# Eight products of TensorE moved in front of the count they stood behind

### What is the reference?

```python
support = input @ weight
mask = (adj != 0).astype(support.dtype)
rank = jnp.cumsum(mask, axis=1)
deg = rank[:, -1:]
k = jnp.minimum(deg, float(MAX_NEIGH))          # MAX_NEIGH = 100
pos = rank - (deg - k)
w = mask * jnp.where(pos > 0, DECAY ** (k - pos), 0.0)   # DECAY = 0.5
out = w @ support + bias
...
x = _layernorm(x + out)
```

### Which lines change?

For steps 124 to 130 the product of step s - 2 is issued in front of count s, and product 129 in front of count 131. Products 130 and 131 stay behind the last count. Nothing else moves.

```diff
     LAG = 2
+    AHEAD = STEPS - 8
...
             for s in range(1, STEPS - 1):
+                if s >= AHEAD:
+                    product(s - LAG)
                 count(s)
                 if s == TURN0:
                     turn(0)
-                if s >= LAG:
+                if LAG <= s < AHEAD:
                     product(s - LAG)
                 if RES0 <= s < RES0 + RES_STEP * CH and (s - RES0) % RES_STEP == 0:
                     residual((s - RES0) // RES_STEP)
+            product(STEPS - 3)
             count(STEPS - 1)
-            product(STEPS - 3)
             product(STEPS - 2)
             product(STEPS - 1)
             turn(1)
```

### Where does the old version spend its time?

One profiled execution on the slowest core, in us unless ns is written; L12 is line 12 of the kernel. 1 busy time (PEld: TensorE's weight loads), 2 busy tenths in 40 slices (PEclk: granted clock), 3 DMA queues, 4 the chain that ended last, 5 costly groups with the idle time before them and its releaser, 6 DMA issues.

```text
span 179.6 us, 3650 instructions
## 1 busy us (share of the span) xinstructions
PE 164.6 (92%) x1400; PEld 84.0 (47%) x1400; DVE 147.7 (82%) x248; ACT 152.1 (85%) x155; POOL 13.6 (8%) x35
## 2 busy tenths in 40 slices
PE   7979889993999999999999999999999999999940
PEld 2746334531435445555555555544445555554420
DVE  4896998964988778898898898887789998988872
ACT  3579775954569959999999999998889999999962
POOL 6000000000000000000000000000000891000040
PEclk9999999999699999999999999999999999999995
DMA  5999999999989989999999999999999999997014
GB/s 189 430 445 416 442 420 471 436 383 460 453 365 464 460 360 431 402 434 425 423 431 427 427 427 423 431 423 423 416 420 422 416 425 405 411 407 311 12 58 175
DMA packets 7215, 70.02 MB, mean 390 GB/s; under 512 B 800, under 2 KB 800, under 8 KB 3360
## 3 DMA queue, kind: packets, MB, share of 16 engines
q1 hardware_dynamic: 7056, 69.55, 92.4%
q10 hardware_dynamic: 144, 0.26, 0.4%
HBM read 68.76 MB, written 1.05 MB: 389 GB/s over the span
## 4 chain that ended last, share of the span: by engine, by line
PE 32%; DMA 31%; ACT 24%; DVE 7%; issue 1%; SPq 1%; DVEq 0%
DMA adj_sb<-in_adj_dram 31%; ACT weights L382 24%; PE sums L319 18%; PE bits L300 12%; DVE marks L441 4%; PE sums L280 2%; DVE ss L506 1%; DVE marks L449 1%; PE sums L329 1%; SPq L202 1%; DVE y L513 0%; ACT sq L399 0%; DVEq L104 0%; SPq L196 0%; SPq L197 0%
## 5 line engine op out<-in xcount | busy, mean ns | idle before, releaser
L382 ACT ACTIVATE weights<-bits,start 128x1024 int16<-128x1024 f32 x128 | 138.3, 1110 | 16.0 <-PE bits L300 15.6
L319 PE MATMUL sums<-weights,parts 128*64 128x512 bf16 x792 | 108.5, 382 | 0.0
L300 PE MATMUL bits<-marks,rule 128*64 128x512 bf16 x528 | 80.3, 384 | 6.7 <-DVE marks L449 5.4
L441 DVE TENSOR_SCALAR marks<-adj_sb 128x2048 bf16<-128x2048 f32 (+1 forms) x69 | 77.8, 1127 | 8.3 <-DMA adj_sb<-in_adj_dram 7.8
L319 PEld LDWEIGHTS sums<-weights,parts 128*64 128x64 bf16 x792 | 46.2, 111 | 40.2 <-issue 1.4
L449 DVE TENSOR_SCALAR marks<-weights 1x1024 int16<-1x1024 int16 x127 | 50.2, 418 | 15.1 <-ACT weights L382 7.8
L300 PEld LDWEIGHTS bits<-marks,rule 128*64 128x64 bf16 x528 | 29.4, 111 | 42.2 <-DVE marks L449 13.2
L256 POOL TENSOR_TENSOR sq<-sq 128x256 f32<-128x256 f32 (+5 forms) x6 | 5.3, 880 | 135.9 <-ACT sq L399 135.5
L280 PE MATMUL sums<-xT_sb,centre 128*64 128x512 f32 x16 | 8.0, 1088 | 0.0
L371 ACT ACTIVATE support<-sums,scale 128x512 f32<-128x512 f32 x4 | 2.7, 687 | 4.4 <-PE sums L274 4.4
L335 PE MATMUL bits<-warm 128*128 128x512 bf16 x12 | 4.1, 512 | 1.2 <-DVE warm L481 1.2
(11 more groups left out here) (54 smaller groups left out, 30.0 us busy)
## 6 DMA issues: line engine op xcount, KB each, us to landing
adj_sb<-in_adj_dram SPq DMA_DIRECT2D x16, 2048.0 KB, 18.5
adj_sb<-in_adj_dram SPq DMA_DIRECT2D x4, 4096.0 KB, 17.9
adj_sb<-in_adj_dram SPq DMA_DIRECT2D x10, 1024.0 KB, 21.0
adj_sb<-in_adj_dram SPq DMA_DIRECT2D x11, 512.0 KB, 20.0
out_dram<-y SPq DMA_DIRECT2D x3, 256.0 KB, 2.1
xT_sb<-in_xwb_dram SPq DMA_DIRECT2D x1, 571.5 KB, 5.5
xT_sb<-in_xwb_dram SPq DMA_DIRECT2D x1, 526.0 KB, 3.7
last_sb<-in_adj_last_dram SPq DMA_DIRECT2D x1, 512.0 KB, 4.5
```

The source lines that it names most:

```text
L300: last = mm(bits[rows, s % 2, lo:lo + H], rule[:, rows], marks[s // 2 % MRING][:, m:m + H], start=True, stop=True)
L319: last = mm(sums[h * D:(h + 1) * D, c], parts[:, k, u, a], w[:, h * H:(h + 1) * H], start=(b == NB - 1 and a == 0), stop=(b == 0 and a == ...
L382: nc.scalar.activation(weights[s % WRING][:, 0:width], bits[:, s % 2, 0:width], ACT.Relu, bias=b0[:, 0:1]).then_inc(weighed, 1)
L441: v.tensor_scalar(marks[s // 2 % MRING][:, lo:lo + size * C], adj_sb[:, slot:slot + size].rearrange("p s e -> p (s e)"), 0.0, None, ALU.no ...
```

### What were the times without the change?

| | before |
|---|---|
| time, median of 3 runs | 181.61 us (181.52 to 181.73) |
| time of the profiled execution | 181.62 us, span 179.6 us |
| PE busy | 164.6 us (92%) |
| ACT busy | 152.1 us (85%) |
| DVE busy | 147.7 us (82%) |
| weighing, 128 x 1024 | 1110 ns mean, x128 |
| count's matmuls | 80.3 us, x528; idle before them 6.7 us |
| product's matmuls | 108.5 us, x792; idle before them 0.0 us |

### What happened to the run time?

Run time went up by 0.52%.

| | before | after |
|---|---|---|
| time, median of 6 runs, same chip | 181.72 us | 182.56 us (182.41 to 182.62) |
| span of the profiled execution | 179.6 us | 180.6 us |
| ratio after to before | | 1.0052 (95% interval 1.0040 to 1.0063) |

The kernel became slower by 0.52%; 0.0052 x 181.72 us is 0.94 us (the two medians lie 0.84 us apart). The lost time lies between product 121, behind which the first moved product stands, and the transposes. Read in the chains of waits, this stretch is 160.02 to 171.08 us before and 160.10 to 172.13 us after, 11.06 against 12.03 us: 0.97 us more. The granted TensorE clock is 1.00 from 140 to 172 us in both kernels, so it isn't the cause.

What follows compares the result with a forecast made beforehand. It took the loop of weighing, product, count, weighing between ScalarE and PE as the bound, 1.22 us a step against PE's 1.08; the transposes move from 171.08 to 171.65, 0.57 us, forecast 182.15 us, range 181.6 to 182.6.

Steps and rivals of the forecast that it cites:

- the last term of the sum: Behind the last count: products 130 and 131, with a short wait for VectorE's half, 170.26 to 171.65 us, given 1.39 us.
- that loop: Weighing s, product s, count s + 2, weighing s + 2: 1.11 + about 0.05 + 0.65 + 0.64 = 2.45 us for two steps.
- The entry: At the first moved product: count 124 starts one product (0.65 us) later, at 161.15 instead of 160.50 us.
- Where PE first waits for VectorE's marks: Kernel before: from step 127 on PE idles 0.37 to 0.47 us before each count, one step in 1.23 to 1.26 us.
- The pace of the loop: From count 125 on each pair of steps takes 2.44 us, where PE alone needed 1.08 us a step.
- the prediction's walk: Count by count from 124 (161.15 us) to 131, which starts near 169.55 and ends near 169.98 us, before near 169.14.
- VectorE's marks would be there before the last count: At count 131, starting near 169.55 us: VectorE's marks are there by then, so no wait for them.
- The way to a faster kernel: Overlap makes the loop cheaper than VectorE's pace, count 131 stays, the shorter pile brings 0.4 us: 181.2 us; faster, chance 0.12.

### Why the prediction had the direction right and the size too small

Put in front was: slower by about 0.54 us (182.15 us; the steps of its own sum give 0.57, 182.18), because a product that waits for weighing s and stands in front of count s + 2 lengthens the loop of weighing, product, count, weighing to 2.44 us for two steps (its terms add up to 2.45). Measured was 0.94 us by the ratio of 1.0052, and 0.97 us more in the trace between the first moved product and the transposes. The mechanism was right; what failed is the last term of the sum, the two products behind the last count, given 1.39 us and measured at 1.65.

The main cause is that loop. In the kernel after, PE waits for ScalarE in front of a product (0.61 and 0.29 us alternately) and ScalarE for PE in front of every second weighing (0.29 us), and the chain repeats 1.12 us weighing, 0.84 us product, 0.45 us count and 0.06 us of issue: 2.48 us from one turn to the next for two steps, 1.24 a step. Before, PE started a count every 1.08 us up to step 127. The other orders show that this sets the time. With the new order for the last four steps alone, where VectorE's marks set a pace of about 1.24 us anyway, the stretch to the transposes was 0.33 us longer than before. With the new order for 24 steps instead of 8 the stretch to the transposes was 3.54 us longer than before instead of 0.97, 0.16 us for each further step, which is 1.24 - 1.08; the time rose from 181.52 to 185.04 us (ratio 1.0164, 1.0113 to 1.0215). So of the 0.97 us, 0.64 are the loop's pace over four steps, and 0.33 are paid once: the one product more that PE does ahead of the first moved count, less what the shorter pile behind the last count gives back. With the weighings of steps 122 to 130 cut to half their columns (0.69 us each; the other half is left out) the changed order took 181.52 us and the old order 181.48 us: nothing was left of the loss. The part paid once went too: 0.43 of the 0.65 us of that product were taken up where the counts had idled for VectorE's marks, the rest behind the last count.

Point by point:

- The entry: count 124 was to come one product later, 0.65 us. Right, 0.66 us.
- Where PE first waits for VectorE's marks in the kernel before: step 127 was said. Count 127 still started 1.08 us behind count 126 (163.74 behind 162.66); count 128 is the first that came late (164.87). The sum does not rest on this.
- The pace of the loop: 2.44 us a pair was walked, 2.48 us measured. With the entry this came to 0.13 us up to count 131 (10.25 us from count 123 to count 131, 10.12 in the prediction's walk).
- That VectorE's marks would be there before the last count: right. The last carry ended at 168.91 us and the count started at 169.75 with no wait for it.
- The end: this is the term that was sized wrong most, and the step that failed. From the start of product 130 to the transposes 1.39 us were given: two products at the pace of a row, 0.65 us each, and 0.09 us of wait. Measured were 1.65 us (170.48 to 172.13). Of the 0.26 us, 0.17 are the end of the last product, 0.04 a longer wait for the half that VectorE weighs, and 0.05 a last product that takes longer behind that wait.
- Together, 0.13 + 0.26 us, with 0.02 us between the last count and product 130, make up, to 0.01 us, the 0.40 us between the predicted shift of the transposes, 0.57 us, and the measured 0.97.
- The way to a faster kernel, that overlap hides the loop and the product taken out of the last pile gives 0.4 us, did not come about. Product 129 left the pile, but the last count came 1.21 us later, and the pile gave back only 0.24 of this. With the new order only for the last four steps, where VectorE's marks set a pace of about 1.24 us and hide the loop, the last count is still 0.56 us late for the extra product at the entry, the pile gives back 0.23, and the time is not to be told from before (181.72 us, ratio 1.0001, 0.9984 to 1.0018).

The 0.17 us can be read in the kernel before. Its three products behind the last count take 2.11 us in the timeline, from the first start to the last end, and 1.94 at the pace of a row:

```profile
168.97 2.11 PE L319 MATMUL sums<-weights,parts 128*64 128x512 bf16 x18
```

The prediction took the start of product 130 from a walk along the timeline and the old end, 171.08 us, from the chain of waits, where the same products begin 0.17 us later, at 169.14. As to the wait: by the pace PE could start product 131 at 171.13 in the kernel after, and it starts at 171.26, 0.12 us after VectorE's half is done (171.14). From there to its end product 131 takes 0.87 us, where the last product of the unbroken row took 0.82 (2.11 less two times 0.65); no run shows why.

The profiler models the ends of matmuls. But VectorE's copy of the sums, which waits for the last product, starts 0.04 to 0.05 us behind this end in both kernels (171.13 behind 171.08, 172.17 behind 172.13). The Trainium skill, "TensorE: Matmul & The Clock Gate", section "Single matmul latency", gives a single bf16 matmul on the full array a constant of about 166 ns on top of its columns at full clock. The 0.17 us here, at a granted clock of 1.00, is of that size, though it rests on the modelled ends and on matmuls that use half of the array's columns.

That no run became faster, not even with the loop shortened, has one visible reason in that run: the last product needs the half that VectorE weighs behind the last count (0.76 us), so a product taken out of the pile in front of it leaves a wait in its place. Product 131 starts there 1.11 us behind product 130 (170.03 behind 168.92) and not 0.65. How much a faster last half would give was not tried.

### What carries over to other kernels?

When an engine takes its instructions in order, ask of each one that is moved forward what it waits for, and whether the instruction it now stands in front of feeds the same wait again. If it does, its time is added to a loop between two engines; divide the sum of the loop by the steps it advances and compare with the pace each engine has alone, at every step of the stretch. Alternating waits of two engines for each other, as 0.61 and 0.29 us here, are how such a loop looks in a timeline, and work placed in front of a wait is only free where its own input comes early enough for it to be done before the wait ends. When a sum takes starts from a timeline and ends from a chain of waits, check first how far the two lie apart for the same instructions: here it was 0.17 us, the largest part of the miss.

### What did the runs show of the hardware?

ScalarE's weighing took 1.11 us at 1024 columns and 0.69 us at 512: 0.42 us for 512 columns, 0.82 ns a column, and, if the time is a straight line through these two sizes, about 0.27 us that do not depend on the columns. Half the columns therefore are not half the time. The Trainium skill, "ScalarE: Activation LUTs", section "Rules for kernel authors", gives about 0.3 us an instruction and 0.83 ns an element. These runs agree.
